# The first x block in two column halves around the first weight chunk, in an expert MLP with a Gram-Schmidt gate

### What is the reference?

```python
E, H, I = (8, 256, 1024)        # experts, model width, inner width
B, S = (4, 256)                 # sequences, tokens each; fp32
h = gelu(einsum('bsh,bhi->bsi', x, Wi[expert_idx]) + bi[expert_idx][:, None, :])
o = einsum('bsi,bih->bsh', h, Wo[expert_idx]) + bo[expert_idx][:, None, :]
r = o + x
hidden = layernorm(r) * gamma[expert_idx] + beta[expert_idx]
...
def gram_schmidt(X):            # X is U or V, 256 x 32
    for i in range(32):
        q = Q[:, i] / (norm(Q[:, i]) + EPS)
        Q = Q.at[:, i].set(q)
        Q = Q.at[:, i + 1:].add(-outer(q, q @ Q[:, i + 1:]))
basis = gram_schmidt(U) @ gram_schmidt(V).T
strength = sigmoid(relu(hidden.mean(1) @ gate_w1.T + gate_b1) @ gate_w2.T + gate_b2) * sigmoid(score)
response = (hidden @ basis) @ basis.T[:, :32] @ resp_w.T + resp_b + safety_bias
out = hidden + strength * response
```

### Which lines change?

The first x block is fetched in two column halves: the half for k = 0 at once, the half for k = 1 behind the first chunk of Wi. U is fetched from ScalarE's queue instead of SP's. VectorE, not ScalarE, casts the high part of Wi chunk 0, as its first work that depends on a load, and then makes two low parts before it turns to the Gram matrix. TensorE runs 6 warm-up products instead of 9, and then the products of units 0 and 1 that need k = 0 alone, with the transposes for k = 1, the bias transpose and the Gram product between them.

```diff
--- before.py
+++ after.py
@@ -164,6 +164,8 @@
         th_out = sem("th_out")
         wi0_hi = sem("wi0_hi")
         wi0_lo = sem("wi0_lo")
+        wi00_hi = sem("wi00_hi")
+        x0_in = sem("x0_in")
         wo0_hi = sem("wo0_hi")
         wo0_lo = sem("wo0_lo")
         w1_hi = sem("w1_hi")
@@ -213,7 +215,7 @@
         resp_banks = [up[2], misc, up[2], misc, up[2], dn[0], dn[1], tp[1]]
         POOL_PAIR = len(RESP_ORDER) - 2
         sum_banks = [tp[1], dn[1]]
-        WARM = 9
+        WARM = 6
 
 
 
@@ -233,8 +235,7 @@
         @block.sync
         def _(sp):
             sp.dma_start(idx[:], itok.rearrange("(a n) -> a n", a=1)).then_inc(idx_in, 16)
-            sp.dma_start(xr[:, 0:TB, :], x_v[:, 0:TB, :]).then_inc(x_in[0], 16)
-            sp.dma_start(UV[:, 0, :, :], U.rearrange("(k p) r -> p k r", p=P)).then_inc(uv_in, 16)
+            sp.dma_start(xr[:, 0:TB, 0:P], x_v[:, 0:TB, 0:P]).then_inc(x0_in, 16)
             sp.wait_ge(idx_in, 16)
             e = [sp.value_load(idx[0:1, 0:1], min_val=0, max_val=E - 1)]
 
@@ -253,6 +254,7 @@
                 cut = slice(c * WCUT, (c + 1) * WCUT)
                 sp.dma_start(wi_raw[:, :, cut], wi_of(0)[:, :, cut]).then_inc(wi_in[c], 16)
                 if c == 0:
+                    sp.dma_start(xr[:, 0:TB, P:H], x_v[:, 0:TB, P:H]).then_inc(x_in[0], 16)
                     e += [sp.value_load(idx[0:1, b:b + 1], min_val=0, max_val=E - 1) for b in range(1, B)]
                     for b in range(B):
                         sp.dma_start(bi_sb[b * NI:(b + 1) * NI, :],
@@ -274,7 +276,7 @@
                 sp.dma_start(bias_raw[96 + j:97 + j, :],
                              src.rearrange("(a n) -> a n", a=1)).then_inc(bias_in, 16)
 
-            sp.wait_ge(wi0_hi, WC)
+            sp.wait_ge(wi0_hi, WC - 1)
             sp.wait_ge(wi0_lo, WC)
             sp.dma_start(wi_raw[:], wi_of(1)).then_inc(wi_in[WC], 16)
             for i in range(2, NB):
@@ -364,6 +366,7 @@
 
             act.wait_ge(consts, 1)
             nc.scalar.activation(act_t[:, 0:1], ident[:, 0:1], ACT.Gelu)
+            act.dma_start(UV[:, 0, :, :], U.rearrange("(k p) r -> p k r", p=P)).then_inc(uv_in, 16)
             act.dma_start(UV[:, 1, :, :], V.rearrange("(k p) r -> p k r", p=P)).then_inc(uv_in, 16)
 
             def tx_evac(blk, k):
@@ -430,11 +433,10 @@
                                      ACT.Copy).then_inc(wi0_hi, 1)
 
             tx_evac(0, 0)
-            w0_part(0)
             tx_evac(0, 1)
-            w0_part(1)
             act.wait_ge(setup_pe, 1)
             nc.scalar.activation(biT[:], misc[:, 0:B * NI], ACT.Copy).then_inc(setup_act, 1)
+            w0_part(1)
             w0_part(2)
             act.wait_ge(setup_act, 1)
             for blk in range(NB):
@@ -630,19 +632,20 @@
 
             v.tensor_scalar(bo_sgn[:], ident[0:2, 1:2], -2.0, 1.0, ALU.mult, ALU.add)
 
+            dve.wait_ge(wi_in[0], 16)
+            v.tensor_copy(wi_cut(wi_hi, 0, 0), wi_raw[:, :, 0:WCUT]).then_inc(wi00_hi, 1)
+            tx_rest(0, 0)
+            dve.wait_ge(wi00_hi, 1)
+            wi_rest(0, 0, wi0_lo)
             dve.wait_ge(gram_pe, 1)
             v.tensor_copy(gram[:], dn[0][0:2 * R, 0:R])
             link(v.tensor_copy(gs[:, 0:R], dn[0][0:2 * R, 0:R]))
             gs_spread(0)
             gs_outer(0)
-
-            tx_rest(0, 0)
-            dve.wait_ge(wi0_hi, 1)
-            wi_rest(0, 0, wi0_lo)
             tx_rest(0, 1)
             gs_step(0)
             for c in (1, 2):
-                dve.wait_ge(wi0_hi, c + 1)
+                dve.wait_ge(wi0_hi, c)
                 wi_rest(0, c, wi0_lo)
 
             for blk in range(NB):
@@ -659,7 +662,7 @@
                     if blk == 0 and it == 1:
                         bo_split()
                     if blk == 0 and it + 3 < WC:
-                        dve.wait_ge(wi0_hi, it + 4)
+                        dve.wait_ge(wi0_hi, it + 3)
                         wi_rest(0, it + 3, wi0_lo)
                     if blk == 0 and it >= NI - 2:
                         for c in (2 * (it - NI + 2), 2 * (it - NI + 2) + 1):
@@ -769,7 +772,7 @@
                     nc.tensor.matmul(up[0][:, 0:P], ident[:], ident[:], start=True, stop=True)
 
             def x_transposes(blk, k):
-                pe.wait_ge(x_in[blk], 16)
+                pe.wait_ge(x0_in if (blk, k) == (0, 0) else x_in[blk], 16)
 
                 if blk >= 1:
                     pe.wait_ge(hlo_done, (blk - 1) * NI + 4 + k)
@@ -804,10 +807,11 @@
                 if t == n - 1:
                     last.then_inc(th_done, 1)
 
+            HH, HL, LH = (wi_hi, xT_hi), (wi_hi, xT_lo), (wi_lo, xT_hi)
+
             def up_unit(u):
 
                 blk, it = divmod(u, NI)
-                b, s = blk // BPS, blk % 2
                 if it >= NI - 2:
                     pe.wait_ge(hlo_done, u - 5)
                 if it == 3 and blk >= 2:
@@ -818,24 +822,38 @@
                     pe.wait_ge(setup_act, 3)
                 if it == 5 and blk == 3:
                     pe.wait_ge(g_act, 2)
+                order = [(0, HH), (0, HL), (1, HH), (0, LH), (1, LH), (1, HL)]
+                for n, (k, part) in enumerate(order):
+                    up_product(u, k, part, n == 0, n == len(order) - 1)
+
+            def up_product(u, k, part, first, final_one):
+                blk, it = divmod(u, NI)
+                b, s = blk // BPS, blk % 2
                 cut = slice(it * P, (it + 1) * P)
-                hh, hl, lh = (wi_hi, xT_hi), (wi_hi, xT_lo), (wi_lo, xT_hi)
-                order = [(0, hh), (0, hl), (1, hh), (0, lh), (1, lh), (1, hl)]
-                for n, (k, (w, xs)) in enumerate(order):
-                    if it == 0:
-
-                        pe.wait_ge(tx_lo if xs is xT_lo else tx_hi, KH * blk + k + 1)
-                    if blk == 0 and k == 0 and xs is xT_hi:
-                        pe.wait_ge(wi0_lo if w is wi_lo else wi0_hi, it * WC // NI + 1)
-                    if blk == BPS and it == 0 and n == 0:
-
-                        pe.wait_ge(wi1_lo, WC - 1)
-                    if blk == BPS and it == NI - NI // WC and n == 0:
-
-                        pe.wait_ge(wi1_lo, WC)
-                    last = nc.tensor.matmul(unit_bank[it][:], w[:, b, k, cut], xs[:, s, k, :],
-                                            start=(n == 0), stop=(n == len(order) - 1))
-                last.then_inc(up_done, 1)
+                w, xs = part
+                if it == 0:
+
+                    pe.wait_ge(tx_lo if xs is xT_lo else tx_hi, KH * blk + k + 1)
+                if blk == 0 and it * WC < NI:
+                    if w is wi_lo:
+                        pe.wait_ge(wi0_lo, 1)
+                    else:
+                        pe.wait_ge(wi00_hi, 1)
+                elif blk == 0 and k == 0 and xs is xT_hi:
+                    if w is wi_lo:
+                        pe.wait_ge(wi0_lo, it * WC // NI + 1)
+                    else:
+                        pe.wait_ge(wi0_hi, it * WC // NI)
+                if blk == BPS and it == 0 and first:
+
+                    pe.wait_ge(wi1_lo, WC - 1)
+                if blk == BPS and it == NI - NI // WC and first:
+
+                    pe.wait_ge(wi1_lo, WC)
+                last = nc.tensor.matmul(unit_bank[it][:], w[:, b, k, cut], xs[:, s, k, :],
+                                        start=first, stop=final_one)
+                if final_one:
+                    last.then_inc(up_done, 1)
 
             def down_tile(d):
 
@@ -997,20 +1015,29 @@
 
             keep_warm(WARM)
             x_transposes(0, 0)
+            up_product(0, 0, HH, True, False)
+            up_product(1, 0, HH, True, False)
+            x_transposes(0, 1)
+            pe.wait_ge(bi_in, 32)
+            nc.tensor.transpose(misc[:, 0:B * NI], bi_sb[:], ident[0:B * NI, 0:B * NI])\
+              .then_inc(setup_pe, 1)
+            for part in (HL, LH):
+                for u in (0, 1):
+                    up_product(u, 0, part, False, False)
             pe.wait_ge(uv_in, 32)
             for m in range(2):
                 for k in range(KH):
                     last = nc.tensor.matmul(dn[0][m * R:(m + 1) * R, 0:R], UV[:, m, k, :], UV[:, m, k, :],
                                             start=(k == 0), stop=(k == KH - 1))
             last.then_inc(gram_pe, 1)
-            x_transposes(0, 1)
-            pe.wait_ge(bi_in, 32)
-            nc.tensor.transpose(misc[:, 0:B * NI], bi_sb[:], ident[0:B * NI, 0:B * NI])\
-              .then_inc(setup_pe, 1)
+            for u in (0, 1):
+                for part in (HH, LH, HL):
+                    up_product(u, 1, part, False, part is HL)
 
             for blk in range(NB):
                 for it in range(NI):
-                    up_unit(blk * NI + it)
+                    if blk > 0 or it > 1:
+                        up_unit(blk * NI + it)
                 if blk + 1 < NB:
                     for k in range(KH):
                         x_transposes(blk + 1, k)
```

### What does the profiler show before the change?

One profiled execution on the slowest core, in us unless ns is written; L12 is line 12 of the kernel. 1 busy time (PEld: TensorE's weight loads), 2 busy tenths in 40 slices (PEclk: granted clock), 3 DMA queues, 4 the chain that ended last, 5 costly groups with the idle time before them and its releaser, 6 DMA issues.

```text
span 133.5 us, 2424 instructions
## 1 busy us (share of the span) xinstructions
PE 124.0 (93%) x773; PEld 106.9 (80%) x773; DVE 100.0 (75%) x335; ACT 64.4 (48%) x122; POOL 68.0 (51%) x127
## 2 busy tenths in 40 slices
PE   5989998699999979999998999999999999999960
PEld 5958877599988869998886999998889587996820
DVE  3088899968888988688879876896984748987541
ACT  4079985521079999401989422019890050411320
POOL 6158555166877656588677666785640101011030
PEclk9999999999999999999999999999999999999855
DMA  2789969991000000000000000000000000304062
GB/s 55 207 233 313 228 110 302 331 289 37 5 2 2 0 0 0 5 2 0 0 0 0 0 5 0 0 0 5 2 0 0 0 0 0 130 32 157 0 221 93
DMA packets 9710, 9.24 MB, mean 69 GB/s; under 512 B 1675, under 2 KB 9443, under 8 KB 9699
## 3 DMA queue, kind: packets, MB, share of 16 engines
q1 hardware_dynamic: 9426, 9.06, 23.3%
q10 hardware_dynamic: 272, 0.03, 0.2%
HBM read 7.00 MB, written 2.10 MB: 68 GB/s over the span
## 4 chain that ended last, share of the span: by engine, by line
PE 35%; POOL 30%; DVE 25%; issue 7%; POOLq 0%; ACT 0%; DVEq 0%
PE dn L873 12%; POOL gs_n L328 11%; POOL gs_f L332 8%; POOL gs_ne L329 6%; PE up L836 5%; DVE gs L539 4%; PE up L769 4%; DVE gs_row L524 4%; POOL rstd L337 3%; DVE bn L570 3%; PE up L932 3%; DVE xr L615 3%; DVE h_lo L561 2%; PE tp L836 2%; DVE wo_lo L510 2%
## 5 line engine op out<-in xcount | busy, mean ns | idle before, releaser
L328 POOL TENSOR_TENSOR gs_n<-gs_row,half_pos 64x1 f32<-64x1 f32 x32 | 23.7, 741 | 24.6 <-DVE gs_row L524 24.4
L873 PE MATMUL dn<-wo_hi,h_lo 128*128 128x256 f32 x128 | 32.7, 289 | 1.3 <-DVE h_lo L561 1.3
L873 PE MATMUL dn<-wo_lo,h_hi 128*128 128x256 f32 x128 | 33.3, 292 | 0.1
L873 PE MATMUL dn<-wo_hi,h_hi 128*128 128x256 f32 x128 | 32.3, 283 | 0.0
L873 PEld LDWEIGHTS dn<-wo_hi,h_lo 128*128 128x128 f32 x128 | 22.6, 190 | 2.2 <-DVE h_lo L561 1.5
L873 PEld LDWEIGHTS dn<-wo_lo,h_hi 128*128 128x128 f32 x128 | 22.7, 190 | 1.4 <-issue 1.3
L393 ACT ACTIVATE h_hi<-up,biT 128x512 fp32r<-128x512 f32 x20 | 13.8, 689 | 20.5 <-PE up L836 18.8
L337 POOL TENSOR_TENSOR rstd<-ve,half_neg 128x1 f32<-128x1 f32 x16 | 10.8, 674 | 24.6 <-DVE ve L578 23.9
L873 PEld LDWEIGHTS dn<-wo_hi,h_hi 128*128 128x128 f32 x128 | 22.7, 190 | 0.3 <-issue 0.2
L332 POOL TENSOR_TENSOR gs_f<-gs_ne,neg_two 64x1 f32<-64x1 f32 x31 | 17.8, 575 | 2.6
L539 DVE SCALAR_TENSOR_TENSOR gs<-gs_t,gs_f,gs 64x32 f32<-64x32 f32 x31 | 7.8, 252 | 12.8 <-POOL gs_f L332 12.8
(11 more groups left out here) (152 smaller groups left out, 234.7 us busy)
## 6 DMA issues: line engine op xcount, KB each, us to landing
xr<-in_x SPq DMA_DIRECT2D x4, 512.0 KB, 7.9
wo_raw<-in_L_cond_Wo SPq DMA_DIRECT2D x2, 1024.0 KB, 6.5
out<-xr SPq DMA_DIRECT2D x8, 256.0 KB, 2.2
wi_raw<-in_L_cond_Wi SPq DMA_DIRECT2D x4, 256.0 KB, 3.6
wi_raw<-in_L_cond_Wi SPq DMA_DIRECT2D x1, 1024.0 KB, 6.6
gb<-in_L_cond_gamma SPq DMA_DIRECT2D x2, 128.0 KB, 4.9
gb<-in_L_cond_beta SPq DMA_DIRECT2D x2, 128.0 KB, 5.9
w_sb<-in_L_cond_gate_w SPq DMA_DIRECT2D x1, 64.0 KB, 6.3
```

Source lines behind the costliest of these rows:

```text
L328: finish(g.tensor_tensor(gs_n[:, i:i + 1], d, half_pos[0:2 * R, :], ALU.pow))
L873: last = nc.tensor.matmul(dn[d % 2][:, 0:H], h[:, k, cut], w[:, b, k, :], start=False, stop=(n == len(order) - 1))
```

### How long did it take before?

| what | value |
| --- | --- |
| time, median of 3 runs | 135.17 us (135.07 to 135.34) |
| the profiled execution: its time, its span | 135.3 us, 133.5 us |
| TensorE (PE) busy | 124.0 us, 93% |
| VectorE (DVE) busy | 100.0 us, 75% |
| ScalarE (ACT) busy | 64.4 us, 48% |
| GpSimd (POOL) busy | 68.0 us, 51% |
| chain that ended last, by engine | PE 35%, POOL 30%, DVE 25%, issue 7% |
| mean granted TensorE clock | 0.971 |

### What was expected?

VectorE's full queue behind Gram-Schmidt was taken to bound block 0: copy 1.8 us late, 0.6 us given back, first elimination 1.2 us late, nearly all reaching the end. 135.17 + 1.1 = 136.3 us; forecast 136.2 us, range 135.0 to 137.1 us.

### Faster or slower?

The kernel now needs 2.5% more time.

The changed kernel takes 138.12 us (median of 6 runs, 137.51 to 139.0) against 135.25 us (6 runs, 135.07 to 136.03) for the kernel before: ratio 1.0247, 95% interval 1.0206 to 1.0288. It is slower, in the direction that was forecast, by nearly three times the 1.0 us forecast (2.87 us between the medians).

A forecast was written before the change was run, and what follows sets the result against it.

The forecast's parts named there:

- what sets the end: Block 0: VectorE's full in-order queue sets TensorE's pace; nearly all of the first elimination's 1.2 us delay reaches the end.
- GpSimd less disturbed: First Gram-Schmidt step: one VectorE subtraction beside GpSimd's factor instead of three, giving back 0.6 of 2.83 us.
- how late the Gram copy comes: VectorE's Gram copy in the opening, behind a summed chain ending at 8.7 us: 1.8 us late.
- The weights: Start of the opening chain: the first weight chunk was estimated to land near 5.8 us.
- The four products ahead of the Gram product: TensorE, after the bias transpose: four products at 0.227 us each, from 7.5 to 8.4 us.
- the start of the first product behind the cast: Opening, from VectorE's weight cast to TensorE's first product: 0.4 us assumed, cast done at 6.2 us.
- the Gram product with its hand-over: TensorE to VectorE, after the four products: 0.3 us assumed, from 8.4 to 8.7 us.
- two products, transposes and bias: TensorE's opening after the cast: products done 6.65, transposes 7.4, bias 7.5 us; 1.3 us in all.

### Why the direction was right and the size was wrong

**The main cause.** The change is slower because it puts the Gram product behind the opening products of units 0 and 1 on TensorE, and the Gram copy, VectorE's first step of Gram-Schmidt, behind the weight work there. Gram-Schmidt is a serial chain of VectorE and GpSimd. Each step ends in an elimination on VectorE, the update of the columns still to come, and the steps stand between VectorE's other work in block 0. The last of that work is h_lo, the low part of the gelu's output, and TensorE waits for it. With the Gram product and its copies put back to the front, and all else of the change kept, the ratio to the kernel before was 1.0036 (0.9999 to 1.0073) instead of 1.0247. With nothing of the change but the late Gram product, the kernel before became slower by a ratio of 1.0175 (1.0129 to 1.0220). Across the traces the delay of the first elimination and that of TensorE's wait for the last h_lo of block 0 were equal as long as the elimination was late:

| kernel | first elimination, us | wait ends, us | delays against before |
| --- | --- | --- | --- |
| before | 9.71 | 24.30 | |
| changed | 13.35 | 27.95 | 3.64 and 3.65 |
| changed, filler products in TensorE's idle time | 11.91 | 26.52 | 2.20 and 2.22 |
| before, Gram product late | 11.48 | 26.08 | 1.77 and 1.78 |
| changed, Gram product alone first | 10.37 | 24.96 | 0.66 and 0.66 |
| changed, product and copies first | 9.14 | 24.22 | -0.57 and -0.08 |

Each row is one profiled execution. The delay at TensorE's wait and the difference of the medians agree within 0.9 us and no better: 3.65 and 2.87 us for the changed kernel, 1.78 and 2.44 for the kernel before with the Gram product late, 0.66 and 1.34 with the Gram product alone first. So that the late start is the cause is shown; its price is known to about a microsecond.

**Right: what sets the end.** The prediction took VectorE's queue, full from the second elimination on, for the limit in block 0, and expected nearly all of the delay to reach the end. The second elimination waits for GpSimd 0.76 us in both profiles, and 3.64 us of delay arrived as 3.65 us at TensorE's wait and as 3.72 us at 128 us. That units 0 and 1 start earlier (7.31 instead of 7.86 us) bought nothing: the first gelu came 3.0 us later than before, since the low part of the second half of x stood behind the Gram copies on VectorE.

**Right: GpSimd less disturbed.** The prediction gave back 0.6 us of the 2.83 us between copy and first elimination, because fewer subtractions of VectorE stand beside GpSimd's part of the step. It is 2.27 us after the change (11.08 to 13.35), 0.56 us less. All of it is one instruction: the addition gs_ne took 0.78 us before, beside the subtraction for the weights' low part, and 0.22 us after, beside none of those. Which subtraction it is matters: the power gs_n took 0.58 us beside the one for x, whose first operand is in PSUM, and 1.79 us beside two for the weights, with both operands in SBUF. The Trainium skill, "GPSIMD Engine Reference", section "Key points", says that GpSimd shares its SBUF interfaces with VectorE and contends with instructions of VectorE that have two SBUF inputs; by that rule, the trace agrees: 0.58 against 1.79 us.

**Wrong: how late the Gram copy comes.** The prediction had it 1.8 us late; it was 4.20, and this is the step that failed: three terms of its sum were mis-sized. (Its sum ended at 136.3 us and its forecast said 136.2; that tenth plays no part.)

- The weights. They were estimated to land near 5.8 us, with no row behind the figure; the cast started at 6.74 us, 0.94 later. The profile of the kernel before has the median of its four weight chunks at 3.6 us from issue to landing, and the first was issued at 3.21 us: that would have given 6.8 us. Other executions with the changed fetch had the cast waiting for it until 6.32 and 6.57 us, so part of this differs from run to run.
- The four products ahead of the Gram product. They were priced at 0.227 us each, the pitch of a long run of products at a full clock, 0.9 us for the four; they took 2.01 us. TensorE had stood idle for 2.04 us for the weight cast (5.27 to 7.31 us), its granted clock then fell to 0.50 (1.2 GHz), and it stayed there over the Gram product. With filler products on the identity in the idle time it stayed at 1.00, the four took 1.14 us, and from cast to Gram copy it took 1.01 us less. So, by one profile of each kernel, 0.87 us of the miss is the clock's, and 0.24 us would be left at the full clock. The Trainium skill, "TensorE: Matmul & The Clock Gate", section "What's actually happening", says that the ratio is set by how busy TensorE has been recently, and that it knows two levels; the traces agree with both: it fell after 2.04 us of idle time and not with filler there, and whole stretches are at 1.00 or at 0.50.
- Smaller: the start of the first product behind the cast (0.57 us, 0.4 assumed) and the Gram product with its hand-over (0.42 us, 0.3 assumed).

Against the predicted steps the measured ones are longer by 0.94 us (the weights), 0.17 (cast to first product), 0.04 (two products, transposes and bias: 1.34 against 1.3), 1.11 (four products: 2.01 against 0.9) and 0.12 (Gram), together 2.38 us: the copy was forecast at 8.7 and came at 11.08 us.

**Not foreseen: about 1 us given back at the end.** In the profiled executions the delay is 3.72 us at 128 us and 2.6 us at the end of the span, since the clock had fallen for the last products in the one of before and had not in the one of after. From the late products on the identity to the end of the span it took 7.75 to 7.76 us in the three profiles whose clock held through them (the changed kernel, and it with the Gram product first, with and without the copies), and 8.87 to 8.98 us in the three whose clock fell (the kernel before, it with a late Gram product, and the changed kernel with filler). Nothing in the change is shown to cause this: among the 13 other runs of the kernel before, four had a mean granted clock of 0.990 to 0.993 and nine one of 0.969 to 0.974. How much it moves the medians is open. These four took 134.27 to 134.79 us and the nine 134.13 to 135.26 us, hardly different, while of the four runs with filler the two at 0.971 and 0.974 took 137.64 and 137.47 us and the two at 0.992 and 0.991 took 136.33 and 136.38 us.

**Left open.** Whether the earlier units could pay at all was not tried further. With the Gram product and its copies put back first, VectorE waited 0.73 us for a later weight chunk and 0.43 us for the gelu behind it, and what it had gained was lost; whether that chunk was late by chance in this one execution is not known. The column-half fetch, VectorE's cast, U's move to the other queue and the fewer warm-up products were measured together, in that same kernel, and never one by one.

### What carries over to other kernels?

Before an engine's opening is reordered for its own sake, find the serial chain that starts there for other engines: a 0.3 us product that feeds 31 dependent steps is worth more at the front than 1.4 us of products that would merely be done earlier. Where a queue behind it is full, its delay arrives nearly one to one, as 3.64 us did here as 3.65. And where a change opens an idle gap on TensorE, price what comes right after it at both clock levels; filler products in the gap are cheap if nothing waits for TensorE there. Here the first product started 0.58 us after the cast with filler and 0.57 us without.

### What did the runs show of the hardware?

- An idle time of 2.04 us on TensorE, behind 3.7 us of small products and transposes, was followed by a fall of the clock, which came about 1.1 us after TensorE had resumed (the mean of 0.72 from 8 to 9 us puts it near 8.44; 0.50 from 9 to 11). Two executions with the Gram product in the gap, idle 1.42 and 1.41 us, kept 1.00 through 14 us.
- On GpSimd a power on one column of 64 partitions took 0.58 us undisturbed, 1.19 us beside one weight subtraction of VectorE, and 1.79 us beside two back to back, although it had started 0.11 us before the first of them; an addition of the same size took 0.22 and 0.79 us.
- VectorE waited for the first weight chunk until 6.32, 6.57 and 6.74 us in three executions with the same order of transfers ahead of it; in a fourth the chunk was there by 6.15 us. So an estimate of that landing needs a width of about 0.6 us.
